# Rounds of 84 units instead of 14, and a table written in 50 pieces, in the attention layer of a graph network

### Which function is being tuned?

```python
q = (rowEmb @ qTrans).reshape(-1, HEADS, head_dim)
k = (colEmb @ kTrans).reshape(-1, HEADS, head_dim)
v = (colEmb @ vTrans).reshape(-1, HEADS, head_dim)
att = jnp.clip(jnp.einsum('ehd,ehd->eh', q, k), -10.0, 10.0)
expAtt = jnp.exp(att)
attNorm = jax.ops.segment_sum(expAtt, rows, num_segments=n_nodes)[rows]
att = expAtt / (attNorm + 1e-08)
res = (att[:, :, None] * v).reshape(-1, EMB)
out = jax.ops.segment_sum(res, rows, num_segments=n_nodes)
```

### What was edited?

`PAIR`, the units in the body of the loop of layer 1, goes from 14 to 84; the number of rounds, `TURNS`, goes from 23 to 3, and the units written out behind the loop from 14 to 84. The loop of the loads on SP keeps two buffers; for its first 300 loads it has six loads and one piece of the table (128 rows of 1152 bytes) to a round, where one DMA wrote the whole table behind the second load. The last wait of SP counts 50 pieces.

```diff
-PAIR = 2 * PER
+PAIR = 12 * PER
 TURNS = (UNITS - PER) // PAIR - 1
 TAIL = PER + TURNS * PAIR
...
             load(0, 0)
             load(1, 1)
-            sp.dma_start(parts_table.rearrange("(t p) w -> p t w", p=P), t["qkv"][:, :, :, :].rearrange("p t c f -> p t (c f)")).then_inc(s_tab, 16)
-            with sp.Fori(0, UNITS // 2 - 1) as o:
+            with sp.Fori(0, NG) as o:
+                for k in range(3):
+                    for s in range(2):
+                        sp.wait_ge(s_gt, o * 6 + (2 * k + s + 1))
+                        load(o * 6 + (2 * k + s + 2), s)
+                sp.dma_start(parts_table[ds(o * P, P), :], t["qkv"][:, ds(o, 1), :, :].rearrange("p t c f -> p (t c f)")).then_inc(s_tab, 16)
+            with sp.Fori(0, UNITS // 2 - 1 - 3 * NG) as o:
                 for s in range(2):
-                    sp.wait_ge(s_gt, o * 2 + s + 1)
-                    load(o * 2 + s + 2, s)
+                    sp.wait_ge(s_gt, o * 2 + (6 * NG + s + 1))
+                    load(o * 2 + (6 * NG + s + 2), s)
...
-            sp.wait_ge(s_tab, 16)
+            sp.wait_ge(s_tab, 16 * NG)
...
                 for r in range(PER, PER + PAIR):
                     v = r + 1
-                    gathers(o * PAIR + v, o * 2 + v // PER, v % PER, v, 0)
-                    add(o * PAIR + (r - 1), o * 2 + (r - 1) // PER, (r - 1) % PER, r - 1, r - 1 < PER)
+                    gathers(o * PAIR + v, o * (PAIR // PER) + v // PER, v % PER, v, 0)
+                    add(o * PAIR + (r - 1), o * (PAIR // PER) + (r - 1) // PER, (r - 1) % PER, r - 1, r - 1 < PER)
...
                 for r in range(PER, PER + PAIR):
-                    work(o * PAIR + r, o * 2 + r // PER, r % PER, r, False, o * PER + (r + 2) // 2)
+                    work(o * PAIR + r, o * (PAIR // PER) + r // PER, r % PER, r, False, o * (PAIR // 2) + (r + 2) // 2)
```

More of the change, by code:

```diff
@@ L65 @@
 assert PER * UB == NT
-PAIR = 2 * PER
+PAIR = 12 * PER
 TURNS = (UNITS - PER) // PAIR - 1
 TAIL = PER + TURNS * PAIR
+assert PAIR % 2 == 0 and PAIR % PER == 0 and 3 * NG < UNITS // 2 - 1
 KEEP = PER
```

### What did one profiled run look like?

How to read it: one execution, slowest core, us unless ns; L and a number is a source line. 1 busy time by engine, 2 the same in 40 slices (tenths; PEclk the granted TensorE clock), 3 DMA queues, 4 the chain that set the end, 5 groups by cost and what they waited for, 6 DMA issues and landing times. The chain is left out here.

```text
span 3806.7 us, 81399 instructions
## 1 busy us (share of the span) xinstructions
PE 2398.5 (63%) x28686; PEld 2005.2 (53%) x28686; DVE 2694.9 (71%) x7882; ACT 818.3 (21%) x2133; POOL 2325.4 (61%) x2318
## 2 busy tenths in 40 slices
PE   4246665555556655556566655777877777777785
PEld 3134443444344443344444443677777777777774
DVE  5357777666677776666777757677877877877776
ACT  1001100111001100011011113333433333333342
POOL 2777777777777777777777400455555545555554
PEclk9766766666667766667667655899999998999998
DMA  3364455555564455556545400533333333333332
GB/s 68 87 161 124 124 136 139 135 132 126 124 160 124 124 128 132 140 131 150 144 124 141 109 1 4 192 113 111 124 111 113 123 112 110 126 111 113 123 113 89
DMA packets 174105, 452.30 MB, mean 119 GB/s; under 512 B 77420, under 2 KB 85388, under 8 KB 155676
## 3 DMA queue, kind: packets, MB, share of 16 engines
q1 hardware_dynamic: 115768, 393.72, 35.6%
q0 software_dynamic: 51712, 53.25, 7.1%
q10 hardware_dynamic: 6372, 1.41, 0.2%
HBM read 383.50 MB, written 64.73 MB: 118 GB/s over the span
## 5 line engine op out<-in xcount | busy, mean ns | idle before, releaser
L405 POOL DMA_INDIRECT gathered<-a_table,block_ids x1612 | 1591.1, 987 | 559.3 <-issue 491.2
L1058 POOL TENSOR_TENSOR messages<-messages 128x476 f32<-128x476 f32 x343 | 336.7, 982 | 754.8 <-DVE messages L1103 754.8
L596 DVE TENSOR_TENSOR messages<-messages 128x256 f32<-128x256 f32 (+1 forms) x441 | 184.4, 418 | 501.2 <-ACT messages L445 489.4
L444 ACT ACTIVATE messages<-before_relu 128x256 f32<-128x256 f32 (+1 forms) x441 | 167.6, 380 | 1531.3 <-PE before_relu L504 1531.3
L504 PE MATMUL before_relu<-rows_of_a,identity_f 128*128 128x256 f32 (+1 forms) x882 | 321.3, 452 | 273.1 <-DMA rows_of_a<-a_rows_by_edge 273.1
L982 PE MATMUL kv_up<-qkv_parts,gathers 128*128 128x128 bf16 x7203 | 481.6, 225 | 0.0
L982 PEld LDWEIGHTS kv_up<-qkv_parts,gathers 128*128 128x128 bf16 x7203 | 429.9, 101 | 0.2
L1019 ACT COPY scatter<-scatter_turned 128x896 bf16<-128x896 bf16 x343 | 310.9, 907 | 553.7 <-PE scatter_turned L969 553.6
L1061 POOL TENSOR_TENSOR messages<-messages 128x476 f32<-128x476 f32 x343 | 392.6, 1145 | 61.2 <-POOL messages L1058 61.2
L1078 DVE TENSOR_SCALAR gathers<-id_rows_spread,iota_part_from 128x1792 bf16<-128x1792 bf16 x343 | 383.8, 1119 | 23.2 <-DMA id_rows_spread<-id_rows 23.2
L1103 DVE TENSOR_TENSOR messages<-kv_up,messages 128x448 f32<-128x448 f32 x343 | 214.3, 625 | 255.3 <-ACT messages L1031 255.3
(11 more groups left out here) (176 smaller groups left out, 3682.2 us busy)
## 6 DMA issues: line engine op xcount, KB each, us to landing
id_rows_spread<-id_rows SPq DMA_DIRECT2D x343, 448.0 KB, 3.6
edges_turned<-edge SPq DMA_DIRECT2D x196, 560.0 KB
rows_of_a<-a_rows_by_edge SPq DMA_DIRECT2D x49, 1120.0 KB, 5.5
a_rows_by_edge<-gathered SPq DMA_DIRECT2D x44, 1120.0 KB, 4.3
gathered<-a_table,block_ids POOLq DMA_INDIRECT x1612
qkv_table<-qkv_parts SPq DMA_DIRECT2D x1, 7200.0 KB, 25.5
a_rows_by_edge<-gathered SPq DMA_DIRECT2D x4, 576.0 KB, 3.0
a_table<-a_rows SPq DMA_DIRECT2D x13, 128.0 KB, 2.0
```

The costliest lines, as they stand in the source:

```text
L405: pool.indirect_dma_start(GB[s][:, k * F:k * F + F], None, atable, bass.IndirectOffsetOnAxis(block_ids[s][:, k:k + 1], 0)).then_inc(s_gb[s ...
L1058: pool.tensor_tensor(m[:, :, 1, :], m[:, :, 0, :], top[:, :, 0, :], ALU.subtract).then_inc(s_r1, 1)
```

### How long did it take before?

| | |
|---|---|
| median of three runs | 3802.05 us |
| profiled execution: time | 3808.52 us |
| profiled execution: span in the trace | 3806.7 us |
| layer 1 in it, first load to last split | 2376 to 3772 us |
| busy share of the span, PE / DVE / ACT / POOL | 63% / 71% / 21% / 61% |
| TensorE's granted clock, mean over the span | 0.771 |
| id loads of layer 1 | 343 of 448 KB, 3.6 us from issue to landing |
| table write of layer 1 | 1 of 7200 KB, 25.5 us from issue to landing |
| instruction fetch (queues q8 and q14) | 253 packets, 3.92 MB |

### What did the forecast say?

It took TensorE's jumps back in layer 1 to lie on the path, and the table's single write to delay ids: 3802.05 - 162 - 17 = 3623 us. It predicted 3622 us, range 3600 to 3655 us.

### Faster or slower?

Run time went down by 4.7%.

The kernel after takes 3622.68 us, the median of three runs (3620.58 to 3623.79), against 3802.05 us. The ratio is 0.9529 with a 95% interval of 0.9507 to 0.955: it is faster by 4.7%, or 179 us.

A forecast was written before the change was run, and what follows sets the result against it.

The forecast's parts named there:

- A jump costs, the end of a round does not: Layer 1's loop: the last round runs into straight code without a gap, so the jump back costs, not a round's end.
- 8.1 us a jump: Layer 1's loop: a 56.52 us round less 14 units at 3.46 us; 20 fewer jumps save 162 us.
- The hole of 8.30 us: GpSimd, last in a unit, shows the same hole at a jump, so the hole lies on the path.
- 44 waits with 152.0 us: TensorE in layer 1: two waits for each of 22 jumps, nothing another engine gave; 6.9 us a jump.
- a slower start: TensorE after a jump: the rest of the 8.1 us a jump beyond its 6.9 us of waits.
- VectorE's one wait of 17.4 us: Third load of ids, held up by the table written in one piece; should go with 50 pieces, 17 us less.
- the 50 pieces: Table writes between id loads, one piece in six units; transfers have room at 0.38 busy, so no cost that shows.
- The strongest way to end slower: TensorE's clock falls to 0.70 without pauses, about 280 us more, some 3900 us; or longer code arrives late; slower: 0.03.

### Why was the prediction right?

The cause of the outcome is the jumps back in TensorE's loop. TensorE loses 6.9 us at each, waiting for its own code, and the whole layer waits with it: 8.2 us a jump, 164.6 us for the 20 jumps that are gone. The table written in pieces adds 16.5 us. Together the two changes gave 179.4 us.

- **A jump costs, the end of a round does not.** The prediction took 8.1 us a jump from the distance of two jumps, 56.52 us, less 14 units at 3.46 us, and 20 jumps fewer: 162 us. With the long rounds alone the kernel took 3638.91 us against 3803.48 us, 164.6 us less, or 8.2 us a jump. The last round still runs into the straight code without a gap. The term held. The hole of 8.30 us that the prediction read in GpSimd's rows is not all the jump's: 1.13 us of idle time stand before an ordinary unit too.
- **It is TensorE's own wait.** The prediction read this from 44 waits with 152.0 us that nothing else explained. With TensorE alone in rounds of 84 the kernel took 3640.17 us, as with all four engines in them (3638.91 us); with the other three alone 3803.75 us, no change.
- **What the wait is.** The prediction left this open. With TensorE's loop body cut from 784 to 392 matmuls (two of the three parts of the q, k and v products left out), all 22 jumps kept, its waits for issue were gone and the kernel took 3624.23 us against 3799.98 us. In 900 us of that loop no instruction packet was fetched, where the kernel before fetched 142 on the queue q8. With the body cut to 56 matmuls each jump cost TensorE 0.2 us, and the kernel took 3623.23 us. So the cost is the fetch of code after a jump: the smaller bodies jump for next to nothing and are not fetched again, the full one is fetched again in every round. Half the work in the body is a different kernel too, but the pace between jumps is the same, 3.46 us a unit, as it is with 56 matmuls, so TensorE does not set it; VectorE, busy 539 of 600 us there, is the busiest engine. The gain is then that of the holes: 22 x 8.2 = 180 us, and 176 us were measured. TensorE's rows around a jump of the kernel before (start, length, idle time before) show the wait in two pieces, 4.22 and 2.81 us. The second stands between the third and the fourth of seven transposes, which need nothing new from another engine:

```profile
2528.85 0.78 PE L975 MATMUL q_up<-qkv_parts,gathers 128*128 x21
2529.46 1.34 PE L982 MATMUL kv_up<-qkv_parts,gathers 128*128 128x128 bf16 x21
2531.25 0.81 PE L991 MATMUL sums<-messages,scatter 128*128 128x204 bf16 x7 [0.45 <-POOL messages L1061]
2536.29 0.50 PE L969 MATMUL scatter_turned<-identity_bf,gathers 128*128 128x128 bf16 x3 [4.22 <-issue]
2539.59 0.61 PE L969 MATMUL scatter_turned<-identity_bf,gathers 128*128 128x128 bf16 x4 [2.81 <-issue]
2540.00 1.33 PE L975 MATMUL q_up<-qkv_parts,gathers 128*128 x21
2541.14 2.43 PE L982 MATMUL kv_up<-qkv_parts,gathers 128*128 128x128 bf16 x21
```

- **What the other 1.3 us are.** Of the 8.2 us, 6.9 are TensorE's wait. The prediction put the rest down to a slower start, and the rows above show one: behind a jump the 21 q products take 1.33 us and the 21 k and v products 2.43 us, against 0.78 and 1.34 us in the unit before, and the granted clock of 2531 to 2544 us, a stretch with a jump in it, is 0.61, against 1.00 between jumps. Over the whole layer (2376 us to its end) the same work keeps TensorE busy for 1074.8 us before and 1029.4 us after, some 2.3 us less for each of 20 jumps, not all of it on the path. No run took the clock by itself away, so the share of the clock is read from rows and not shown by experiment.

```profile
2531.00:2544.00 13.00, 5.71 (x61) 5.14 (x62) 4.29 (x8) 1.79 (x4) 3.30 (x4) 0.61 0.22 74
```

- **The table.** The prediction gave back VectorE's one wait of 17.4 us for the third load of ids, which the table's single write holds up, and priced the 50 pieces at nothing. With the pieces alone the kernel took 3786.97 us against 3803.48 us (ratio 0.9944 to 0.9971, so 11 to 21 us), and VectorE waited for ids only at the start of the layer. A piece of 144 KB lands in 3.5 us, and the id loads still land in 3.6 us.
- **The strongest way to end slower did not come.** The prediction's fear was that TensorE's clock falls without the pauses, or that longer code arrives too slowly. The granted clock is 1.00 in 290 us without a jump (mean of the layer 0.92 before, 0.99 after), and the longer code, read straight on, shows no wait of TensorE outside the 2 jumps.

In the Trainium skill, the page "Runtime: NRT & Kernel Launch", section "Instruction fetch mechanics", says that fetching ahead is sequential in blocks of 16 KiB, and that a taken branch whose target is outside the current window of two pages forces a fetch before execution goes on. The packets agree in size (2.33 MB in 142 packets is 16.4 KB each), and the waits at jumps agree with the rule. The same section gives TensorE an instruction memory of 128 KiB, which is eight such blocks. Neither size agrees with TensorE's loop here. In the kernel after, 61 packets came on q8 in the 480 us from 3020 to 3500 us, which hold no jump, so some 6.2 packets for 14 units, an estimate from that row. The body of 392 matmuls, half of that, would be some 3.2 packets, an estimate too, and it was never fetched again: more than two pages stayed at hand. The full body of some 6.2 packets is below eight, and it was fetched again in every round. The measurement decides. The kernel before moved 8.9 packets in each round, more than its body has. Whether the packets beyond the body push its start out was not tested.

### What carries over to other kernels?

Look in the waits for an engine that waits for "issue" as often as a loop jumps back, or twice as often, as here, and compare the distance of two jumps with the pace between them, in the rows of the engine that comes last in a unit. What is left over, times the jumps that go, is the gain of fewer rounds. Two ways give it: a body so long that jumps are rare, as here, or one so short that its code stays at hand, which the lines of the instruction queues show at once (no packets while the loop runs). The second way is shown here only by leaving work out; no run tried a shorter body with all its work. Only the engine with the long program needs it: for TensorE, with 784 matmuls in the body, a jump cost 8.2 us of the kernel, while 20 jumps more or fewer in the other three engines moved the time by nothing.

### What was not expected of the hardware?

The limit lies between two sizes that look alike: a body of 392 matmuls (each with its weight load) is not fetched again in 900 us, one of 784 is fetched whole in every round, and more than whole. The kernel before moved 142 packets in 900 us, 8.9 in each round of 56.5 us, where straight code needs some 6.2 for the same 14 units, an estimate from 61 packets in 480 us; so between two and three packets a round are fetched beyond the need. A limit shows on VectorE too, at another size: with 14 units in its body it shows no wait for issue at its jumps, with 84 units it waits 3 to 4 us at each of 2 jumps. In the same 900 us the queue q14 moved 55 packets with all engines in rounds of 84, and none in the kernel before or with TensorE alone in such rounds. These waits of VectorE fell together with jumps of TensorE, so they cost nothing to be seen.

With TensorE's body at 56 matmuls its granted clock in 2400 to 3000 us was 0.52, with 157 of 600 us busy, near the lower of its two levels (1.2 and 2.4 GHz). The kernel took 3623.23 us all the same, as VectorE set the pace.
